# Mask of every second last-layer tile copied to PSUM by ScalarE, reciprocals of softmax sums through 32x32 transposes, and a new order of the program

## What was changed

Three things are changed. (1) In layer 3 the T tiles of pieces 1 and 3 of each step no longer get the two mask matmuls. ScalarE copies the mask (128x512) into the PSUM bank ahead of them, a new operation M, placed in the order right behind the operation that used this bank before, and the two scores matmuls accumulate on it without a start. The R matmuls of layer 3 are widened from 99 to 128 output rows and only the first of the four starts the bank, so that all of the bank is written. (2) The reciprocals of the sums were two DVE instructions of 128x128 for each group. A sum is the same on the 32 (layer 3: 16) rows of its head; so DVE now transposes the sums in 32x32 blocks from PSUM to SBUF, takes the reciprocal of one column of each block (128x8, layer 3: 128x16), and transposes a broadcast of that back. (3) PLAN and EVENTS have new numbers, so the order of all engines' programs is new in places; some waits that stood only at the first job of a pair now stand at each, as either may come first. The diff leaves out most of the numbers of EVENTS.

```diff
@@ -101,107 +101,116 @@
 PLAN = {
-    0: dict(at=0, lead=10.58, rows=1.69, attend=[5.4, 6.83], normal=[4.6, 6.67, 9.41]),
-    1: dict(at=35.006, lead=10.47, rows=0.45, attend=[4.02, 6.01], normal=[1.93, 3.57, 3.91]),
-    2: dict(at=67.385, lead=9.94, rows=1.12, attend=[5.93, 7.97], normal=[5.94, 6.67, 7.27]),
-    3: dict(at=101.529, lead=11.04, rows=2.16, attend=[5.63, 7.44], normal=[3.29, 4.83, 8.65]),
-    4: dict(at=135.418, lead=5.98, rows=1.78, attend=[5.74, 5.92], normal=[2.83, 3.86, 5.35]),
-    5: dict(at=239.939, lead=8.26, rows=2.41, attend=[5.3, 5.42], normal=[2.31, 4.59, 5.22]),
-    6: dict(at=261.915, lead=6.2, rows=1.57, attend=[8.98, 9.04], normal=[8.34, 9.13, 12.17]),
-    7: dict(at=304.52, lead=6.32, rows=0.64, attend=[4.07, 5.49], normal=[1.89, 3.39, 4.57]),
-    8: dict(at=421.237, lead=6.62, rows=1.42, attend=[6.12, 6.42], normal=[2.47, 3.82, 5.62], halve=2.38),
-    9: dict(at=453.187, lead=6.55, rows=0.85, attend=[4.79, 6.69], normal=[2.85, 3.42, 4.62], halve=1.69),
+    0: dict(at=7.4838, lead=10.58, rows=1.69, attend=[5.4, 6.83], normal=[4.7879, 7.5842, 9.136]),
+    1: dict(at=42.43, lead=10.47, rows=0.45, attend=[4.02, 6.1033], normal=[1.7719, 3.5722, 3.91]),
+    2: dict(at=74.8557, lead=9.9558, rows=1.12, attend=[5.6585, 7.97], normal=[5.3152, 7.0875, 7.27]),
+    3: dict(at=109.0128, lead=11.04, rows=2.1768, attend=[5.63, 7.44], normal=[4.6254, 5.2589, 6.23]),
+    4: dict(at=142.9018, lead=5.9171, rows=1.78, attend=[5.8988, 5.8998], normal=[3.4243, 3.86, 4.2091]),
+    5: dict(at=258.8597, lead=7.9987, rows=2.41, attend=[5.3, 5.406], normal=[3.966, 4.59, 5.22]),
+    6: dict(at=280.6737, lead=6.2163, rows=1.5395, attend=[8.98, 9.04], normal=[8.34, 9.2339, 11.7608]),
+    7: dict(at=320.2969, lead=6.32, rows=0.64, attend=[3.9433, 5.49], normal=[1.8122, 3.39, 4.6069]),
+    8: dict(at=456.9708, lead=6.6744, rows=1.5119, attend=[6.5848, 6.5858], normal=[2.47, 3.82, 4.607], halve=2.8802, fill=(1, 3)),
+    9: dict(at=489.0047, lead=5.6455, rows=0.85, attend=[4.79, 6.69], normal=[2.8862, 3.42, 10.2787], halve=0.3082, fill=(1, 3)),
 }
 EVENTS = [
...
-    (494.865, "P", 9, "O1"), (497.927, "last_stats", 1, 0), (507.06, "J", 9, "O1"), (510.698, "last_stats", 1, 1), (530.067, "last_apply", 1, 0),
-    (577.795, "last_apply", 1, 1),
...
+    (627.6333, "last_apply", 1, 1),
@@ -230,7 +239,15 @@
     for at, *op in EVENTS:
         put(at, tuple(op))
     placed.sort(key=lambda x: x[0])
-    return [op for _, op in placed]
+    script = []
+    users = [op for _, op in placed if op[0] in ("T", "R", "fc")]
+    fills = {users[n - 2]: ("M",) + op[1:] for n, op in enumerate(users)
+             if op[0] == "T" and op[3] in PLAN[op[1]].get("fill", ()) and op[2] + op[3]}
+    for _, op in placed:
+        script.append(op)
+        if op in fills:
+            script.append(fills[op])
+    return script
 
 
 class Weight:
@@ -283,7 +300,7 @@
     at = {}
     jobs, banks, splits, attended, results = {}, {}, {}, {}, {}
     scores, steps, groups, row_sets, norms, pieces, masks = {}, {}, {}, {}, {}, {}, {}
-    halves, gelus = {}, {}
+    halves, gelus, fills = {}, {}, {}
     jobs_before = {}
     nat_slot, stored_before, moved_after = {}, {}, {}
     stores_on, moves_on, held = [0] * NAT_SLOTS, {}, {}
@@ -309,6 +326,8 @@
             banks[op] = len(banks)
         elif kind == "gelu":
             gelus[op[1:]] = len(gelus)
+        elif kind == "M":
+            fills[op[1:]] = len(fills)
         elif kind == "A":
             steps.setdefault(op[1:3], len(steps))
         elif kind == "B":
@@ -401,10 +420,11 @@
     QM8 = pl.new("query_mask_bytes", [P, DM], U8, r8_at + 4096)
     PS = pl.new("probs_halved", [P, 4, TOK], F32, xn_at)
     PS3 = pl.new("probs_halved_3", [P, 4, TOK], F32, c_at)
-    NM3 = pl.new("minus_max_3", [P, 2, 2, 2, L3.depth], F32R, xn_at)
+    NM3 = pl.new("minus_max_3", [P, 2, 2, 2, P], F32R, xn_at)
     BV = pl.new("value_bias", [P, DM], F32)
     BO = pl.new("out_bias", [P, DM], F32)
     RC = pl.new("reciprocals", [P, TOK], F32)
+    RT = pl.new("reciprocals_turned", [P, 16], F32)
     IDF = pl.new("ident", [P, P], F32)
     IDR = pl.new("ident_r", [P, P], F32R)
     NM = pl.new("minus_max", [P, 2, 1, 2, L0.depth], F32R)
@@ -508,6 +528,8 @@
     act_ready, act_done = sem("act_ready"), sem("act_done")
     values_done, halved, av_done, recip_done, norm_done = (
         sem("values_done"), sem("halved"), sem("av_done"), sem("recip_done"), sem("norm_done"))
+    sums_turned, inverted = sem("sums_turned"), sem("inverted")
+    filled_done = sem("filled_done")
     a_hi, a_lo, a_half, half_raw, half_high = (
         sem("a_hi"), sem("a_lo"), sem("a_half"), sem("half_raw"), sem("half_high"))
     job_ready, bank_free, lo_done = sem("job_ready"), [sem("bank_free0"), sem("bank_free1")], sem("lo_done")
@@ -628,26 +650,33 @@
 
                 layer = UNITS[u][0]
                 bank = ab_free(("R", u, s))
+                covers = layer.row_tiles == 2
                 sets = scores[u, s + layer.row_steps - 1, 3]
                 pe.wait_ge(maxima_done, sets + 1)
                 nm = minus_max(u, s)
                 for t in range(layer.row_tiles):
                     for i in range(2):
-                        last = pe.matmul(bank[0:layer.depth, t * TOK + i * P:t * TOK + (i + 1) * P],
-                                         nm[:, t, i, :], IDR[:, :], start=True, stop=True)
+                        last = pe.matmul(bank[0:nm.shape[-1], t * TOK + i * P:t * TOK + (i + 1) * P],
+                                         nm[:, t, i, :], IDR[:, :], start=not covers or t + i == 0, stop=True,
+                                         skip_group_check=covers)
                 last.then_inc(act_ready, 1)
 
             def do_scores_t(u, s, j):
 
                 layer = UNITS[u][0]
-                bank = ab_free(("T", u, s, j))
+                filled = ("M", u, s, j) in at
+                if filled:
+                    pe.wait_ge(filled_done, fills[u, s, j] + 1)
+                    bank = AB[:, banks["T", u, s, j] % 2, :]
+                else:
+                    bank = ab_free(("T", u, s, j))
                 if j == 0 and s % layer.row_steps == 0:
                     pe.wait_ge(act_done, banks["R", u, s] + 1)
                 qt, q0, head, k0 = transposed(layer, s, j)
                 slot = key_slot(layer, head)
                 par = u % 2
                 masked = layer.name == 3
-                if masked:
+                if masked and not filled:
                     for h in (HI, LO):
                         pe.matmul(bank, IDR[:, :], mask_split(par)[:, h].rearrange("p k n -> p (k n)"),
                                   start=h == HI, stop=False)
@@ -655,7 +684,8 @@
                     k = k0 + kk
                     blk = 2 * slot + k // 2 if layer.name == 0 else slot
                     last = pe.matmul(bank[:, kk * TOK:(kk + 1) * TOK], KS[0:layer.depth, par, blk, (k % 2) * P:(k % 2 + 1) * P],
-                                     stack_q(u, layer.depth, qt, q0, TOK), start=not masked, stop=not masked or kk == 1)
+                                     stack_q(u, layer.depth, qt, q0, TOK), start=not masked, stop=not masked or kk == 1,
+                                     skip_group_check=filled)
                 last.then_inc(act_ready, 1)
 
             def do_attend(u, s, part):
@@ -700,26 +730,28 @@
                         pe.wait_ge(w0_lo, {"K": 1, "Q": 2, "V": 3}[job])
                     if job == "Q":
                         pe.wait_ge(x_lo, b + 1)
-                    elif job == "K":
+                    else:
                         pe.wait_ge(c_lo, b + 1)
                     return
-                if job == "CT0":
+                if job[:2] == "CT":
                     pe.wait_ge(ln_done, norms[u] + 1)
-                elif job == "XT0" and name == 1:
+                elif job[:2] == "XT" and name == 1:
                     pe.wait_ge(y_ready, 2 * b + 2)
-                elif job == "XT0" and name == 2:
+                elif job[:2] == "XT" and name == 2:
                     pe.wait_ge(ln_done, norms[u] + 1)
-                elif job == "XT0":
+                elif job[:2] == "XT":
                     pe.wait_ge(ff_done, 2 * b + 2)
-                elif job == "FT0":
+                elif job[:2] == "FT":
                     pe.wait_ge(ln_done, norms[f"f{b}"] + 1)
-                elif job == "Q0":
-                    pe.wait_ge(*lows(u, "XT1"))
-                elif job == "K0" and name == 1:
-                    pe.wait_ge(*lows(u, "CT1"))
-                elif job == "K0":
+                elif job[0] == "Q":
+                    for n in range(2):
+                        pe.wait_ge(*lows(u, f"XT{n}"))
+                elif job[0] in "KV" and name == 1:
+                    for n in range(2):
+                        pe.wait_ge(*lows(u, f"CT{n}"))
+                elif job[0] in "KV":
                     pe.wait_ge(c_lo, ctx_splits[u] + 1)
```

(86 more changed lines are left out.)

## What the kernel has to compute

```python
# layer 0: 16 heads of 16, 512 queries and keys (channels are the sequence); mean and std of the attended values
attn = softmax(einsum('bhqd,bhdk->bhqk', q * scale, k))
mean = einsum('bhqk,bhkd->bhqd', attn, v); ex2 = einsum('bhqk,bhkd->bhqd', attn, v * v)
out = instance_norm(x) * sqrt(relu(ex2 - mean * mean)) + mean
# layers 1 and 2: 16 heads of 32, 256 queries and keys, then an output projection and a residual;
# layer 2 then has a feed-forward block 512 -> 2048 -> 512 with gelu
# layer 3: 32 query heads of 16, 8 key and value heads
q = q.reshape(b, l, KVH, GROUPS, HD).transpose(0, 2, 3, 1, 4)
scores = einsum('bkgld,bksd->bkgls', q, k) * scale
scores = scores + encoder_attention_mask[:, :, None, :, :]   # a full 256x256 additive mask
attn = softmax(scores, axis=-1)
out = einsum('bkgls,bksd->bkgld', attn, v)
out = out.transpose(0, 3, 1, 2, 4).reshape(b, l, H) @ Wo + bo
x = layer_norm(out + hidden_state) * gamma + beta
```

## The kernel as it stood

| what | value |
|---|---|
| time of three runs | 635.15 us median (633.1 to 637.76) |
| span of the profiled core (core 1) | 637.3 us |
| spans of the eight cores | 622.6 to 637.3 us |
| PE, matmul, busy | 585.9 us (92%) |
| DVE busy | 384.8 us (60%) |
| ACT busy | 340.6 us (53%) |
| POOL busy | 294.3 us (46%) |
| granted TensorE clock, mean of core 1 | 0.959 |
| chain that ended last | PE 73%, POOL 6%, ACT 6%, DMA 6%, DVE 4% |

### Profiler output for the unedited kernel

The page is one execution under the profiler, slowest core; times in us unless marked ns, Lnnn a source line. Parts: engine busy times, 40 slices in busy tenths (PEclk is TensorE's granted clock), DMA queues, the critical chain, the costliest instruction groups (busy, mean ns, idle before and its releaser), DMA issues.

```text
span 637.3 us, 12037 instructions; the slowest of 8 cores (622.6 to 637.3 us)
## 1 busy us (share of the span) xinstructions
PE 585.9 (92%) x4664; PEld 447.0 (70%) x4664; DVE 384.8 (60%) x806; ACT 340.6 (53%) x615; POOL 294.3 (46%) x269
## 2 busy tenths in 40 slices
PE   3689999999999998989998899999999889999995
PEld 2555556566677667778876676899998777777763
DVE  3166677776865464345475588744743256776775
ACT  5535557576876577545736636553442444544450
POOL 4710234347146116795413753555743133954462
PEclk9659999999999999998997999999999989999999
DMA  4891224217213614883666655142530611600001
GB/s 128 212 244 40 70 72 104 65 45 191 77 62 116 165 45 152 243 225 119 166 166 200 144 167 194 29 154 70 163 92 1 166 46 56 166 1 2 1 26 41
DMA packets 36760, 70.50 MB, mean 111 GB/s; under 512 B 6764, under 2 KB 8640, under 8 KB 35424
## 3 DMA queue, kind: packets, MB, share of 16 engines
q1 hardware_dynamic: 34544, 57.94, 33.9%
q10 hardware_dynamic: 2160, 11.80, 5.3%
HBM read 51.22 MB, written 16.25 MB: 106 GB/s over the span
## 4 chain that ended last, share of the span: by engine, by line
PE 73%; POOL 6%; ACT 6%; DMA 6%; DVE 4%; issue 3%; SPq 2%; DVEq 0%; ACTq 0%; POOLq 0%
PE jobs L275 18%; PE attended L689 15%; PE scores_t L657 9%; PE scores L618 9%; PE scores_t L275 7%; PE scores_t L652 5%; PE scores L275 3%; PE attended L275 3%; ACT probs L865 2%; PE scores_t L636 2%; DMA weights_a_raw<-w_wq 1%; DVE minus_max L1075 1%; DMA query_stack<-bounce 1%; SPq L1662 1%; DMA mask_bytes<-key_mask 1%
## 5 line engine op out<-in xcount | busy, mean ns | idle before, releaser
L865 ACT ACTIVATE probs<-scores_t 128x512 f32<-128x512 f32 x256 | 146.5, 598 | 116.9 <-PE scores_t L657 111.8
L1075 DVE TENSOR_REDUCE minus_max<-scores 128x1 fp32r<-128x512 f32 (+1 forms) x192 | 125.6, 680 | 75.3 <-PE scores L618 74.9
L618 PE MATMUL scores<-key_stack,query_stack 97*128 97x512 f32 (+2 forms) x384 | 112.9, 355 | 10.2 <-issue 5.4
L657 PEld LDWEIGHTS scores_t<-query_stack,key_stack 101*128 101x128 f32 (+1 forms) x512 | 90.8, 194 | 36.6 <-ACT probs L865 15.5
L657 PE MATMUL scores_t<-query_stack,key_stack 101*128 101x256 f32 (+1 forms) x512 | 109.7, 300 | 5.5 <-ACT probs L865 4.6
L1084 DVE RECIPROCAL reciprocals<-attended 128x128 f32<-128x128 f32 x80 | 74.2, 941 | 39.9 <-PE attended L689 39.8
L618 PEld LDWEIGHTS scores<-key_stack,query_stack 97*128 97x128 f32 (+1 forms) x384 | 66.4, 197 | 32.7 <-DVE minus_max L1075 16.4
L689 PE MATMUL attended<-probs,values 128*32 128x256 f32 x1024 | 70.8, 396 | 3.3 <-ACT probs L865 3.0
L1065 DVE CUSTOM_DVE_ANT_0 scores<-scores,mask_clamped 128x256 f32<-128x256 f32 x128 | 51.5, 450 | 32.4 <-PE scores L618 31.9
L1347 POOL TENSOR_TENSOR natural<-natural 128x512 fp32r<-128x512 f32 (+1 forms) x28 | 35.1, 1253 | 61.6 <-ACT natural L921 43.5
L885 ACT ACTIVATE query_stack<-scores_t 5x512 fp32r<-5x512 f32 (+2 forms) x48 | 35.2, 734 | 34.3 <-PE scores_t L636 33.6
(11 more groups left out here) (183 smaller groups left out, 988.5 us busy)
## 6 DMA issues: line engine op xcount, KB each, us to landing
bounce<-natural SPq DMA_DIRECT2D x28, 512.0 KB, 3.7
query_stack<-bounce SPq DMA_DIRECT2D x48, 256.0 KB, 4.6
key_stack<-bounce SPq DMA_DIRECT2D x24, 256.0 KB, 5.4
ff_chunk_raw<-w_fc SPq DMA_DIRECT2D x16, 256.0 KB, 2.9
ff_chunk_raw<-w_proj SPq DMA_DIRECT2D x16, 256.0 KB, 3.3
key_stack<-bounce SPq DMA_DIRECT2D x24, 128.0 KB, 5.3
ctx_raw<-ctx SPq DMA_DIRECT2D x4, 512.0 KB, 5.1
weights_b_raw<-w_wk ACTq DMA_DIRECT2D x2, 1024.0 KB, 6.0
```

The lines of the kernel that those rows point to most:

```text
L618: last = pe.matmul(SB[:, n % 2, i * layer.keys:(i + 1) * layer.keys], stack_q(u, depth, qt, q0 + i * P, P), keys, start=True, stop=True)
L657: last = pe.matmul(bank[:, kk * TOK:(kk + 1) * TOK], KS[0:layer.depth, par, blk, (k % 2) * P:(k % 2 + 1) * P], stack_q(u, layer.depth, qt, ...
L865: act.activation(PR[:, steps[u, s] % 2, j, :], AB[:, v % 2, :], ACT.Exp, scale=layer.scale).then_inc(act_done, 1)
L1075: dve.tensor_reduce(dst, src, AX.X, ALU.max, negate=True).then_inc(maxima_done, 1)
```

## Forecast, written ahead of the run

The prediction took TensorE to bound layer 3, where the mask change acts. From 635 us it took 16 for mask matmuls, gave back 3, and took 1 each for reciprocals and order: 620 us, 8 times in 10 between 611 and 630.

## On the chip

Run time went down by 1.3%.

| | before | after |
|---|---|---|
| time | 634.59 us median of 4 (633.1 to 637.76) | 627.7 us median of 4 (624.0 to 630.42) |
| ratio | | 0.9874, 95% interval 0.9837 to 0.9912 |
| spans of the eight cores, mean | 628.2 us | 617.8 us |

What follows compares the result with a forecast made beforehand.

Steps and rivals of the forecast that it cites:

- the largest term: Layer 3, mask copies: 16 us of mask matmuls leave TensorE, 3 us taken back for waits and VectorE nearing the limit.
- where 2 had been counted: Reciprocals about 1 us at the end of the path; new order 1 us in the PE-bound stages.
- TensorE bounds layer 3, and 32 mask pairs of 0.50 us leave it: Layer 3, pieces 1 and 3 of 16 steps: TensorE is the limit, and 32 x 0.50 = 16 us leave it.
- That 3 of these 16 us come back as waits around the copy, and 13 show in the time: Layer 3: 3 us taken back, as exponential, copy, scores follow in each bank and VectorE comes near the limit.
- The reciprocals are off the path and give 1 us at the end: VectorE not the limit in most stages; about 1 us gained at the end, where two reciprocals of 0.97 us stand.
- The new order gives 1 us: PE-bound stages: 1 us of gain, nothing at the start; the order can shift a few microseconds either way.
- The rival, TensorE waiting 0.60 us at each of the 32 tiles: Layer 3: copy delays exponential, +19 us against -16, order adds waits; about 640 us. No own chance; over 1% slower 0.04.

## Afterwards

### Why the forecast got the direction and not the size

The forecast was 620 us, 8 times in 10 between 611 and 630. The measured 627.7 us lie inside, near the slow end, with half of the forecast gain. In the stretch of layer 3 (units 8 and 9, from the first exponential of unit 8 to the end of the last; medians of eight cores) the kernel became 8.6 us shorter (102.7 to 94.1), and behind the last exponential 0.6 us longer (14.3 to 14.9). That makes 8.0 us, which agrees with the 6.9 us of the time (6 to 10 by the interval of the ratio). The miss lies nearly all in the largest term, 13 us forecast for the mask copies and 6.1 measured. Order and reciprocals came to 1.9 us together (2.5 in the stretch, less 0.6 behind it) where 2 had been counted, but by luck: neither came where it had been put.

**TensorE bounds layer 3, and 32 mask pairs of 0.50 us leave it: right.** The time from the starts of mask matmuls to the next start on TensorE fell by 15.8 us in the stretch, against the changed kernel with the mask matmuls put back. The copies took 604 ns, as estimated.

**That 3 of these 16 us come back as waits around the copy, and 13 show in the time: wrong; this is the step that failed.** They shortened the stretch by 6.1 us (100.2 us with the copies undone, 94.1 with them). The other 9.6 us came back on TensorE in three terms, read from the starts of its matmuls:
- The two scores matmuls of a tile without mask matmuls take 0.34 us from start to start in most places, where they took 0.24 behind the mask pair: 3.0 us in all. Some 1.8 us of this had been there before under another name: behind attended values the first mask matmul had been followed after 0.336 us and not 0.236 (13 tiles), behind the turned maxima after 0.287 (9 tiles). This delay hits whichever matmul comes first there, so it didn't leave with the mask. In 8 more tiles it is tied to the copy: 0.223 us with it, 0.120 with copy and mask left out. With the exponential cut to 64 columns the term did not fall (18.7 us on these matmuls, 18.5 in the changed kernel).
- The matmuls that turn the maxima (R) were widened from 99 to 128 output rows, which are the columns of their weights, so that the whole bank is written: 2.7 us. They follow each other in 0.112 us instead of 0.087. With the width kept and copy and mask left out, 1.3 us of the 2.7 stayed; the other 1.4 are waits for the copy.
- The intervals that begin with a matmul of the other scores (queries on the partitions) grew by 3.9 us. They hold waits for ScalarE, in the loop over the two PSUM banks: exponential, copy, scores, exponential. With the copy and the mask left out altogether the stretch was 92.5 us, just 1.6 less, and these intervals were as long (18.9 us, 19.0 in the changed kernel); with the exponential cut from 598 to 223 ns the stretch was 91.5 us, 2.6 less. So the loop holds TensorE whether or not the copy stands in it: it now arrives before ScalarE has freed the bank or copied the maxima, which the mask matmuls had hidden.

The forecast had 3 us for all of this, and had it as a wait around the copy alone. It left out that a matmul's neighbours pay for its going. An account of what stood around the removed matmuls was needed: a delay that the next matmul inherits, and the latency of the other engine, which their time had covered.

The Trainium skill has a rule that bears on the width of R. On the page "TensorE: Matmul & The Clock Gate", section "LDWEIGHTS (loading the stationary operand)", a load takes P / 1.2 ns with P the columns of the weights, whatever the rows. By that rule 99 columns are 83 ns and 128 columns 107 ns (an estimate from that page). The trace agrees: R matmuls are spaced by 87 and 112 ns, each about 5 ns more.

**The reciprocals are off the path and give 1 us at the end: wrong in both halves.** With the reciprocals of before in the changed kernel the time behind the last exponential was the same 14.9 us, so the end gained nothing from them. There the chain of the changed kernel waits for GpSimd instead, which does a split and a norm between the halvings of the last step:

```profile
604.12 1.15 POOL attended_split L1504
...
606.11 2.96 POOL probs_halved L1414 x2
609.11 0.64 PE attended L719 x8
609.74 5.96 PE jobs L292 x24
```

But that run took 633.2 us instead of 627.7, ratios to the kernel before of 0.9907 to 0.9974 and 0.9837 to 0.9912: 3.8 us of it in one unit of layer 0, and 0.9 us in layer 3, where maxima of VectorE came late. The 3.8 us are a coincidence that the longer reciprocals brought about. With them a small VectorE instruction (the mask row, one partition) started 0.08 us behind a GpSimd instruction instead of 0.19 us ahead of it, and took 3.21 us instead of 0.42, to 0.28 us behind the end of GpSimd's work, on all eight cores; TensorE then waited 3.5 us for the maximum behind it. An average of 60% busy VectorE does not show this. So the changed kernel escapes this loss by a margin of 0.19 us in one place, and not by a lighter VectorE as such. That GpSimd held the mask row up is read from the times; no run moved GpSimd's work away.

**The new order gives 1 us: the size was off in layer 3, and open ahead of it.** With the order of before, copies and new reciprocals in place, the stretch was 97.6 us, 3.5 more, and the time 630.5 us. So the copies and the order belong together. The first exponential comes 4.6 us earlier in the new order (38.1 against 42.7 us), but the four units of layer 0 then take 182.6 us instead of 180.3. Layer 3 began at 508.6 us in the changed kernel, but at 510.6 to 513.7 us in three runs with the same program up to there, against 511.2 in the kernel before; no gain at that point can be claimed.

**The rival, TensorE waiting 0.60 us at each of the 32 tiles, did not come.** In 15 tiles TensorE's load followed the end of the copy by 0.05 us, so there it was the copy that let it go. With 16 tiles, 13 of these among them, given back to mask matmuls the stretch was 95.5 us, so they still brought 1.4 us. The 16 others brought 4.7.

**The cause of the measured outcome.** The mask copies are the main part: undoing them alone brings the kernel to 635.1 us (0.9933 to 0.9993 of before). They give 6.1 us of the stretch and not 16, because TensorE's freed time goes partly to wider matmuls and to delays that the mask matmuls had only carried, and for the larger part to waiting for ScalarE. Order and reciprocals give the other 2.5 us of the 8.6 (102.7 to 100.2 us). How the waits for ScalarE divide between exponential, copy and copied maxima is open: with the short exponential the intervals of the other scores were still 2.6 us longer than with the copies undone.

### What to carry to other kernels

When matmuls are taken from a full TensorE, price the neighbours too: read from start to start what the same small matmuls take behind a long one and behind each other group, whether the long one's own time holds a delay that will stay, and which engine's latency it covered. Removing 64 matmuls worth 15.8 us gave 6.1; even with nothing in their place it gave 7.7. Half of the copies, put where TensorE came late anyway, gave 4.7 of the 6.1. And a cheaper operation on an engine with 40% idle time can still be worth several microseconds by the moment at which the next instruction starts: undo each part alone before calling it neutral, and look for an instruction that takes longer there than elsewhere before naming a cause.

### What was not expected of the hardware

VectorE's reciprocal got longer steeply with the elements of a partition: 128x128 (from PSUM) took 941 ns, 128x16 250 ns and 128x8 199 ns (from SBUF), about 6.2 ns for each further element. A 32x32-block transpose of 128x256 from PSUM took 444 ns, so two transposes around a small reciprocal (0.44 + 0.20 + 0.45 us) do in 1.09 us what took 1.88. The groups after, core 2:

```profile
L1122 DVE STREAM_TRANSPOSE reciprocals<-attended 128x256 f32<-128x256 f32 x40 | 17.8, 444 | 25.1 <-PE attended L719 25.1
...
L1131 DVE RECIPROCAL reciprocals_turned<-reciprocals 128x8 f32<-128x8 f32 x32 | 6.4, 199 | 0.6
...
L1131 DVE RECIPROCAL reciprocals_turned<-reciprocals 128x16 f32<-128x16 f32 x8 | 2.0, 250 | 0.1
```

A VectorE instruction on a single partition took 0.42 us where it began ahead of a GpSimd instruction, and 1.15 or 3.21 us where it began 0.08 to 0.28 us behind one: each time it ended 0.28 us behind GpSimd's end, in the second case behind two GpSimd instructions in a row. Maxima, which read PSUM, took 0.69 us beside GpSimd as elsewhere (at 86.23 us in the changed kernel, core 2). The lines are shown with the run that had the old reciprocals.
